# Delta-rule attention and mixture of experts on one core: the attention output formed from the solved values on VectorE, in place of a matmul on TensorE

## What was changed

The matmul outputs and ScalarE's take_ks are gone. values_left subtracts the bank of the state read directly. take_o now forms o as v + keep * w in four scalar_tensor_tensor instructions of 128 columns, one for each head, from the bank of corrected_values; keep is g beta - 1, made by the new function keep_share_pair in four small instructions for each pair of tiles, from the sums of squares ss, the inverse norms rn and beta. key_norms_pair writes its clamped sums into a buffer of its own, ssm. transpose_o and state_update have additional waits, v is held until take_o, and state_update waits for take_o, since it writes the bank that take_o reads. The lists of steps of GpSimd, ScalarE, VectorE and TensorE are laid out anew; keep_share_pair stands after sigmoid_pair in VectorE's list. Of the four lists only TensorE's is shown. The experts stage is not touched.

```diff
--- before.py
+++ after.py
@@ -192,6 +192,8 @@
         eb = sb("eb", [P, 4, H])
         ebh = sb("ebh", [P, 2, H])
         beta = sb("beta", [P, 4, H])
+        ssm = sb("ssm", [P, 4, H])
+        keep = sb("keep", [P, 4, H])
         attnT = sb("attnT", [P, 4, D])
         U = sb("U", [P, 2, D])
         Z = sb("Z", [P, 4, D])
...
@@ -403,7 +406,8 @@
             def key_scale_pair(tile):
                 m = pair_no(tile)
                 pool.wait_ge(ssm_d, m + 1)
-                pool.tensor_tensor(rn[:, both(tile), :], ss[:, both(tile), :], const("half").unsqueeze(1).to_broadcast([P, 2, H]),
+                need(pool, keep_d, m - 1)
+                pool.tensor_tensor(rn[:, both(tile), :], ssm[:, both(tile), :], const("half").unsqueeze(1).to_broadcast([P, 2, H]),
                                    ALU.pow).then_inc(rn_d, 1)
 
             def keys(tile):
...
@@ -529,7 +533,7 @@
                 act.wait_ge(h_d, n + 1)
                 need(act, kT_p, n - 1)
                 need(act, kdw_d, n - 1)
-                need(act, rn_d, pair_no(tile) - 1)
+                need(act, keep_d, pair_no(tile) - 1)
                 for i in range(H):
                     last = act.activation(k[:, b, i * P:(i + 1) * P], h[:, b, i * P:(i + 1) * P], ACT.Square,
                                           accum_out=ss[:, tile[1], i:i + 1])
@@ -551,7 +555,7 @@
             def take_v(tile):
                 n, s = no(tile), tile[1]
                 act.wait_ge(v_p, n + 1)
-                need(act, vleft_d, n - 3)
+                need(act, o_d, n - 3)
                 act.activation(v[:, s, :], first[s % 2][:, :], ACT.Copy).then_inc(v_d, 1)
 
             def exp_beta_pair(tile):
@@ -572,12 +576,6 @@
                 n, s = no(tile), tile[1]
                 act.wait_ge(Z12_p, n + 1)
                 act.activation(heads(Z[:, s, :])[lower, :, upper], halves(inv[s % 2])[lower], ACT.Copy, scale=-1.0).then_inc(Z12_d, 1)
-
-            def take_ks(tile):
-                n, b = no(tile), tile[1] % 2
-                act.wait_ge(KS_p, n + 1)
-                need(act, OT_p, n - 1)
-                act.activation(o[:, b, :], stage[b][:, :], ACT.Copy).then_inc(KS_d, 1)
 
             def take_oT(tile):
                 n, b = no(tile), tile[1] % 2
...
@@ -679,7 +675,8 @@
             def key_norms_pair(tile):
                 dve.wait_ge(ss_d, no(tile) + 2)
 
-                dve.tensor_scalar(ss[:, both(tile), :], ss[:, both(tile), :], 1e-24, None, ALU.max).then_inc(ssm_d, 1)
+                need(dve, rn_d, pair_no(tile) - 1)
+                dve.tensor_scalar(ssm[:, both(tile), :], ss[:, both(tile), :], 1e-24, None, ALU.max).then_inc(ssm_d, 1)
 
             def beta_sum_pair(tile):
                 dve.wait_ge(eb_p, no(tile) + 2)
@@ -695,10 +692,24 @@
                 dve.wait_ge(eb1_d, pair_no(tile) + 1)
                 dve.reciprocal(beta[:, both(tile), :], eb[:, both(tile), :]).then_inc(beta_d, 1)
 
+            def keep_share_pair(tile):
+
+                m = pair_no(tile)
+                dve.wait_ge(rn_d, m + 1)
+                need(dve, o_d, no(tile) - 2)
+                dve.tensor_tensor(keep[:, both(tile), :], rn[:, both(tile), :], rn[:, both(tile), :], ALU.mult).then_inc(g1_d, 1)
+                dve.wait_ge(g1_d, m + 1)
+                dve.tensor_tensor(keep[:, both(tile), :], keep[:, both(tile), :], ss[:, both(tile), :], ALU.mult).then_inc(g2_d, 1)
+                dve.wait_ge(g2_d, m + 1)
+                dve.wait_ge(beta_d, m + 1)
+                dve.tensor_tensor(keep[:, both(tile), :], keep[:, both(tile), :], beta[:, both(tile), :], ALU.mult).then_inc(g3_d, 1)
+                dve.wait_ge(g3_d, m + 1)
+                dve.tensor_scalar(keep[:, both(tile), :], keep[:, both(tile), :], -1.0, None, ALU.add).then_inc(keep_d, 1)
+
             def attention(tile):
                 n, s = no(tile), tile[1]
                 dve.wait_ge(G_p, n + 1)
-                need(dve, O_p, n - 3)
+                need(dve, U_d, n - 3)
                 dve.tensor_tensor(heads(attnT[:, s, :]), heads(first[s % 2][:, :]), decay_t[:, :, :], ALU.mult).then_inc(attnT_d, 1)
 
             def first_z(tile):
@@ -736,15 +747,22 @@
             def values_left(tile):
 
                 n, s = no(tile), tile[1]
-                dve.wait_ge(KS_d, n + 1)
+                dve.wait_ge(KS_p, n + 1)
                 dve.wait_ge(v_d, n + 1)
                 need(dve, V_p, n - 1)
-                dve.tensor_tensor(vleft[:, s % 2, :], v[:, s, :], o[:, s % 2, :], ALU.subtract).then_inc(vleft_d, 1)
+                dve.tensor_tensor(vleft[:, s % 2, :], v[:, s, :], stage[s % 2][:, :], ALU.subtract).then_inc(vleft_d, 1)
 
             def take_o(tile):
-                n, b = no(tile), tile[1] % 2
-                dve.wait_ge(O_p, n + 1)
-                dve.tensor_tensor(o[:, b, :], o[:, b, :], stage[b][:, :], ALU.add).then_inc(o_d, 1)
+
+                n, s = no(tile), tile[1]
+                b = s % 2
+                dve.wait_ge(V_p, n + 1)
+                dve.wait_ge(keep_d, pair_no(tile) + 1)
+                need(dve, OT_p, n - 1)
+                for i in range(H):
+                    last = dve.scalar_tensor_tensor(out=o[:, b, i * P:(i + 1) * P], in0=stage2[b][:, i * P:(i + 1) * P], scalar=keep[:, s, i:i + 1],
+                                                    in1=v[:, s, i * P:(i + 1) * P], op0=ALU.mult, op1=ALU.add)
+                last.then_inc(o_d, 1)
 
             def new_values(tile):
                 n, s = no(tile), tile[1]
...
@@ -1064,22 +1084,18 @@
                     last = nc.tensor.matmul(stage2[s % 2][:, col(i)], Z[:, s, col(i)], vleft[:, s % 2, col(i)], start=True, stop=True)
                 last.then_inc(V_p, 1)
 
-            def outputs(tile):
-                n, s = no(tile), tile[1]
-                pe.wait_ge(vnew_d, n + 1)
-                for i in range(H):
-                    last = nc.tensor.matmul(stage[s % 2][:, col(i)], attnT[:, s, col(i)], vnew[:, s % 2, col(i)], start=True, stop=True)
-                last.then_inc(O_p, 1)
-
             def transpose_o(tile):
                 n, b = no(tile), tile[1] % 2
                 pe.wait_ge(o_d, n + 1)
+                pe.wait_ge(vleft_d, n + 1)
                 for i in range(H):
                     last = nc.tensor.transpose(stage[b][:, col(i)], o[:, b, col(i)], ident)
                 last.then_inc(OT_p, 1)
 
             def state_update(tile):
                 n, s = no(tile), tile[1]
+                pe.wait_ge(vnew_d, n + 1)
+                pe.wait_ge(o_d, n + 1)
                 for i in range(H):
                     last = nc.tensor.matmul(stage2[s % 2][:, col(i)], kdw[:, s, col(i)], vnew[:, s % 2, col(i)], start=True, stop=True)
                 last.then_inc(S_p, 1)
@@ -1130,58 +1146,58 @@
                         step(tile, *args)
 
                 a, b = slice(0, 1), slice(1, 2)
-                each(route[a], corner_m)
-                each(scan[b], gram)
-                each(route[b], product_h, 2, 0)
-                each(route[a], read_state)
-                each(inverse[a], transpose_h)
-                each(route[b], corner_t)
-                each(place, transpose_h2)
-                each(route[a], corner_z)
-                each(route[b], corner_m)
-                each(route[b], read_state)
-                each(inverse[b], transpose_h)
-                each(place[a], logits)
-                each(scan[a], product_zu, 0)
-                each(route[b], corner_z)
-                each(scan[a], product_h, 0, 0)
-                each(place[b], logits)
-                each(route[a], corrected_values)
-                each(scan[a], product_h, 0, 1)
-                each(scan[b], product_zu, 0)
-                each(inverse[a], values)
-                each(scan[b], product_h, 0, 0)
-                each(scan[a], product_h, 0, 2)
-                each(route[a], outputs)
-                each(route[a], state_update)
-                each(scan[b], product_h, 0, 1)
-                each(scan[a], product_zu, 1)
-                each(route[b], corrected_values)
-                each(scan[a], product_h, 1, 0)
-                each(scan[b], product_h, 0, 2)
-                each(inverse[b], values)
+                each(scan[a], product_h, 1, 1)
                 each(scan[b], product_zu, 1)
-                each(scan[a], product_h, 1, 1)
-                each(inverse[a], transpose_k)
-                each(route[a], transpose_o)
-                each(route[b], outputs)
+                each(route[b], state_update)
+                each(route[b], transpose_o)
                 each(scan[a], product_h, 1, 2)
                 each(scan[b], product_h, 1, 0)
+                each(inverse[a], beta_logits)
                 each(inverse[b], transpose_k)
-                each(route[b], state_update)
-                each(route[b], transpose_o)
+                each(scan[b], product_h, 1, 1)
                 each(scan[a], product_zu, 2)
```

(160 more changed lines are left out.)

## The computation

```python
# x: layer norm of the input; per head, keys k are x over its norm, beta = sigmoid(x @ W_beta.T)
v = (x @ W_write.T) * beta;  k_beta = k * beta
A0 = jnp.tril(-(k_beta @ k.T) * L, -1);  A = solve_triangular(eye - A0, eye)
v = A @ v;  k_cumdecay = A @ (k_beta * decay_exp)
def step(S, inp):
    attn = jnp.tril((k_i @ k_i.T) * L)               # diagonal included
    v_new = v_i - kcd_i @ S
    o_i = k_i * de @ S + attn @ v_new
    S_new = chunk_total_decay * S + (k_i * dw).T @ v_new
    return S_new, o_i
# residual, then x @ W_read.T; layer norm; top 8 of 64 experts by softmax of x @ gate_w.T;
# silu(h @ w_gate) * (h @ w_up) @ w_down of each chosen expert, summed with its weight
```

## The kernel as it stood

| what | value |
|---|---|
| median of 3 runs | 5542.43 us (5533.84 to 5551.35) |
| the profiled execution's own time | 5530.75 us |
| its span | 5529.0 us |
| mean granted TensorE clock | 0.984 of full speed |
| TensorE matmul busy | 5325.6 us (96%) |
| VectorE busy | 2197.3 us (40%) |
| ScalarE busy | 1949.8 us (35%) |
| GpSimd busy | 3188.7 us (58%) |

### Its profile

The page is one execution under the profiler, slowest core; times in us unless marked ns, Lnnn a source line. Parts: engine busy times, 40 slices in busy tenths (PEclk is TensorE's granted clock), DMA queues, the critical chain, the costliest instruction groups (busy, mean ns, idle before and its releaser), DMA issues.

```text
span 5529.0 us, 146113 instructions
## 1 busy us (share of the span) xinstructions
PE 5325.6 (96%) x39556; PEld 4855.5 (88%) x39557; DVE 2197.3 (40%) x5031; ACT 1949.8 (35%) x3966; POOL 3188.7 (58%) x2320
## 2 busy tenths in 40 slices
PE   7999999999959999999999999999999999999998
PEld 6888888888849999999999999999999999999998
DVE  5888877777742222222222222222222222222222
ACT  3333333333223333333333333333333333333333
POOL 4677777777754555555555555555555545555554
PEclk9999999999979999999999999999999999999999
DMA  2111111011025554555554554555555455445544
GB/s 84 36 36 37 36 36 36 27 36 35 29 68 123 111 109 107 123 111 116 115 112 105 125 110 104 124 112 109 118 112 110 108 123 108 108 108 123 111 107 105
DMA packets 258359, 504.77 MB, mean 91 GB/s; under 512 B 118402, under 2 KB 118659, under 8 KB 249412
## 3 DMA queue, kind: packets, MB, share of 16 engines
q0 software_dynamic: 138640, 287.15, 27.7%
q1 hardware_dynamic: 119476, 214.36, 11.8%
HBM read 319.88 MB, written 181.48 MB: 91 GB/s over the span
## 4 chain that ended last, share of the span: by engine, by line
PE 69%; DMA 1%; issue 0%; ACT 0%; ACTq 0%; DVE 0%; SPq 0%; POOLq 0%; POOL 0%
PE bank L1597 21%; PE bank L1599 20%; PE bank L1598 20%; PE bank L1591 4%; PE bank L1618 3%; DMA out<-y,slot_b 0%; DMA raw<-in_w_experts 0%; DMA slot_b<-slots 0%; DMA xg<-h_rows,slot_b 0%; ACT whi L1523 0%; DVE wlo L1395 0%; ACTq L1529 0%; POOLq L1495 0%; POOL out L1488 0%; ACTq L1530 0%
## 5 line engine op out<-in xcount | busy, mean ns | idle before, releaser
L1597 PE MATMUL bank<-whi,xhi 128*128 x4352 | 1514.1, 348 | 11.0 <-issue 6.4
L1598 PE MATMUL bank<-wlo,xhi 128*128 x4352 | 1467.0, 337 | 0.0
L1599 PE MATMUL bank<-whi,xlo 128*128 x4352 | 1466.9, 337 | 0.0
L1488 POOL DMA_INDIRECT out<-y,slot_b x544 | 859.6, 1580 | 919.7 <-DMA out<-y,slot_b 585.7
L1481 POOL DMA_INDIRECT xg<-h_rows,slot_b x549 | 545.2, 993 | 867.1 <-DMA slot_b<-slots 317.8
L1410 DVE TENSOR_TENSOR hm<-sg,bank 128x384 f32<-128x384 f32 x544 | 301.4, 554 | 1610.3 <-ACT sg L1549 1610.3
L1597 PEld LDWEIGHTS bank<-whi,xhi 128*128 128x128 f32 x4352 | 817.3, 188 | 31.2 <-issue 25.3
L1415 DVE TENSOR_TENSOR hlo<-bank,hhi 128x384 fp32r<-128x384 f32 x544 | 303.4, 558 | 1302.1 <-ACT hhi L1554 1302.1
L1598 PEld LDWEIGHTS bank<-wlo,xhi 128*128 128x128 f32 x4352 | 818.2, 188 | 0.0
L1599 PEld LDWEIGHTS bank<-whi,xlo 128*128 128x128 f32 x4352 | 816.4, 188 | 0.0
L1560 ACT ACTIVATE y<-bank,slot_b 128x512 f32<-128x512 f32 x544 | 374.9, 689 | 1104.5 <-PE bank L1599 995.7
(11 more groups left out here) (213 smaller groups left out, 7560.5 us busy)
## 6 DMA issues: line engine op xcount, KB each, us to landing
raw<-in_w_experts SPq DMA_DIRECT2D x66, 2304.0 KB, 10.0
x<-in_x SPq DMA_DIRECT2D x64, 256.0 KB, 2.6
out<-x SPq DMA_DIRECT2D x64, 256.0 KB, 3.1
h_rows<-h SPq DMA_DIRECT2D x64, 256.0 KB, 2.0
slot_b<-slots SPq DMA_DIRECT2D x549, 1.0 KB, 1.7
xg<-h_rows,slot_b POOLq DMA_INDIRECT x549, 3.8
out<-y,slot_b POOLq DMA_INDIRECT x544, 4.7
slots<-pay,posi POOLq DMA_INDIRECT x512, 2.1
```

The source lines that it names most:

```text
L1488: pool.indirect_dma_start(out_d, bass.IndirectOffsetOnAxis(ap=slot_b[:, j, 0:1], axis=0), y[:, j % 4, :], None, compute_op=ALU.add).then_i ...
L1597: nc.tensor.matmul(out, hi, w_hi[:, bass.ds(at, width)], start=start, stop=False)
L1598: nc.tensor.matmul(out, hi, w_lo[:, bass.ds(at, width)], start=False, stop=False)
L1599: return nc.tensor.matmul(out, lo, w_hi[:, bass.ds(at, width)], start=False, stop=stop)
```

## Forecast, written ahead of the run

The prediction took TensorE to set the pace in attention, with the experts stage untouched: 64 us saved by the removed product, a quarter lost to new waits, so 5542 - 48 = 5494 us, range 5455 to 5530 us.

## On the chip

New time over old: 0.9825, so faster.

The kernel after takes 5445.14 us (5441.45 to 5448.07, 4 runs) where the kernel before takes 5541.45 us: a ratio of 0.9825, 95% interval 0.9808 to 0.9842. Run again beside the later experiments it took 5434.13 us, ratio 0.982 (0.980 to 0.984).

The account below looks back on a forecast made before the run.

Parts of the forecast that it names:

- TensorE sets the pace of the attention stage: Attention stage: TensorE is busy 285 of 300 us, VectorE 237 and 234, ScalarE about 104.
- The product takes 1.0 us for a tile, so 64 us: TensorE, attention tiles: the product of attn and v_new goes, 1.0 us each, giving 64 us back over 64 tiles.
- A quarter of it is lost to new waits: Attention stage: a quarter of the 64 us goes to new waits between TensorE and VectorE, leaving 48 us.
- VectorE's added work of 1.1 us for a tile: VectorE, attention tiles: output instructions add 0.68 us, four small ones 0.4 us; busy 87% where it was 79%.
- The strongest rival: Attention stage: VectorE keeps its idle time, 1.1 us a tile lengthens the period, 5612 us; slower had chance 0.08.
- the shorter chain lets the order be tighter: Attention stage: the removed chain (copy, subtract, product, add) becomes shorter and allows a tighter order; no size given.

## Afterwards

### Why the prediction was wrong: the order of work had no term in its sum

The kernel became 96 us faster (5541 to 5445 us, ratio 0.9825, interval 0.9808 to 0.9842), where 48 us were forecast. The main cause has two halves of about equal size. Forming the output on VectorE, with TensorE's product gone, gives 43 us by itself: with the old order of steps the kernel took 5490 us beside 5533 (ratio 0.9919). The new order of steps on top of that gives some 50 us more (ratio 0.9825, and 0.982 when run again), and the attention stage ends 56 us earlier by it in the traces. The same comes out from the other side: with the whole change made but the product still computed by TensorE, the kernel took 5478 us beside 5533, 54 us less for a TensorE that has as many matmuls as before. The forecast priced the first half alone.

Step by step (a slot is one round of the schedule, in which each phase works on two tiles; it takes 46.24 us in the kernel before and 44.02 us in the kernel after, at full clock):

- TensorE sets the pace of the attention stage: right. With the product computed again, a slot grew from 44.02 to 45.12 us, while VectorE's and ScalarE's busy times did not grow (38.0 and 37.5 us, 15.6 and 15.6 us).
- The product takes 1.0 us for a tile, so 64 us: right as time on TensorE (its busy time in a slot fell by 1.9 us with the product gone in the old order), but that is not what it is worth. In the old order 1.5 us came back of 2.0 for a slot, and in the new order it is 1.1 us, because TensorE has 1.7 us of waits in a slot there, and the product fills some of them.
- A quarter of it is lost to new waits: this share was taken from no row, and by luck it has the right size for the old order, 1.5 of 2.0 us. There TensorE's idle time rose from 2.4 to 2.8 us in a slot.
- VectorE's added work of 1.1 us for a tile: right in the parts. The output's four instructions take 4 x 333 ns where one took 678, and keep takes 849 ns for a pair, together 1.08 us for a tile. Its share of time came out at 86%, 257 of 300 us, where 87% was forecast, and this is luck: other instructions of VectorE became shorter (the last section has them), so that its busy time in a slot rose by 0.5 us and not by the 2.2 us of the new work. The strongest rival, that VectorE's idle time stays and its added work lengthens the period, did not happen: VectorE's idle time in an undisturbed slot went from 8.8 to 6.0 us.
- The step that failed: the sum stopped at the product. It kept the old stage for all the rest. The prediction says in words that the shorter chain lets the order be tighter, but gives that no term, though the steps' places in four lists were new; the runs showed some 50 us for it. It also passed over a number in the very rows that it took the busy times from, a granted clock of 0.97: slots with a lower clock took 28 us of the stage beyond their undisturbed length.

How the order's part is made up was read from the slots. From the formula alone in the old order to the kernel after, the attention stage ends 56 us earlier. Of these 21 us are slots in which the clock fell (six at 48.28 in place of 44.74 us, none after), 20 us the shorter slot at full clock (28 x 0.72), 10 us the earlier start and 5 us the end. Not every execution is free of falls: in the second profile of the kernel after one fall touched two neighbouring slots, which together took 1.4 us more.

That idle pieces of TensorE bring the fall about is shown by the run that only filled them. In the kernel before TensorE stands idle in five pieces of 0.27 to 0.56 us, from 774 to 782 us, and then runs at 0.50 of its clock until about 788.7 us. Such stretches stand in 13 of 28 slots, which together take 28 us more than undisturbed ones. With 19 transposes in a slot put into these places, read by nobody, the clock stayed at 1.00 in every full slot and the kernel took 5491 us in place of 5533; 13 us of that is a slot that was also 0.48 us shorter at full clock. But the pieces are not enough for a fall: the slot ahead of the one described has the same five at the same places, and its clock stays at 1.00. The kernel after waits in fewer places: TensorE's waits in one undisturbed slot there are these three.

```profile
822.78 0.66 PE L1120 MATMUL bank<-cst,h 128*128 128x128 f32 x4 [0.37 <-ACT h L529]
826.64 0.68 PE L1023 MATMUL bank<-ZT,U 64*64 64x64 f32 x16 [0.79 <-DVE ZT L726]
862.25 0.68 PE L1034 MATMUL bank<-Zc,zuT 64*64 64x64 f32 x16 [0.53 <-DVE zuT L731]
```

This agrees with what the Trainium skill says of another kernel on the page "TensorE: Matmul & The Clock Gate", in the section "A second HAM failure mode: psum-queue depth-cycling": frequent micro-idles between groups of matmuls can make the clock swing between half and full rate, with throughput lost although the single matmul at full clock is no slower.

What stays open: which of the moved steps shortened the slot at full clock and the start. No run moved one step alone, and none had the new order with the old formula, so it is not shown that the order would be worth as much without the shorter chain of the new formula. In which slots the clock falls stays open too. And the clock's part and the rest of the order's part were parted by arithmetic on slots, not by a run that has one without the other at no cost.

### What to carry to other kernels

Where the granted clock of the pacing engine is below 1.00 in a stage, cut the stage into its periods and look at the clock of each: the periods with a lower clock are a cost of their own, and the waits ahead of the fall are the suspects, which a run with these waits filled can test. A matmul taken off the pacing engine is worth the busy time that goes with it less the idle time that its neighbours then show, here 0.75 of its length in one order and 0.55 in the other. A change that brings a new order of steps has two prices; give the order one, even if only as a wider range upwards.

### What the runs showed that was not expected

Neither the length nor the number of the pauses says by itself whether the clock falls. In the kernel after, TensorE idles 1.90 us in one piece in the slot from 729.7 to 775.8 us, and the clock stays at 1.00 in that slot:

```profile
756.17 0.66 PE L982 MATMUL bank<-cst,k 128*128 128x128 f32 x4 [1.90 <-POOL k L416]
```

In the kernel before, the longest of the five pieces ahead of a fall to half the clock is 0.56 us, and in the slot ahead the same five bring no fall. In the second profile of the kernel after, TensorE had been busy without a pause for some 35 us when one piece of 1.47 us came, and from about 863.5 to 866.9 us the clock was at 0.50. The piece, and then the two slots that the fall touches:

```profile
862.51 0.68 PE L1034 MATMUL bank<-Zc,zuT 64*64 64x64 f32 x16 [1.47 <-DVE zuT L731]
```

```profile
819.12:864.68 45.56, 42.92 (x542) 36.96 (x540) 39.52 (x117) 16.45 (x53) 35.92 (x36) 0.99 0.11 37
864.68:908.52 43.84, 43.23 (x542) 37.48 (x541) 37.37 (x114) 14.75 (x47) 34.74 (x34) 0.97 0.13 39
```

Small instructions of VectorE became several times shorter. In the kernel before the payload's product (16 columns) runs while GpSimd multiplies, and ends with it. Timeline, first VectorE and then GpSimd:

```profile
219.30 1.24 DVE L820 TENSOR_TENSOR pay<-top,tsum 128x16 f32<-128x16 f32 x1
```

```profile
218.91 1.60 POOL L442 TENSOR_TENSOR Z<-U,cst 128x512 f32<-128x512 f32 x1
```

In the kernel after it runs between two GpSimd instructions and takes 0.17 us:

```profile
830.30 0.17 DVE L838 TENSOR_TENSOR pay<-top,tsum 128x16 f32<-128x16 f32 x1
```

With the update of tok (678 to 169 ns) and sel (1004 to 207 ns) that is 2.4 us less in a slot, against 0.78 us more for the two first_z (417 to 808 ns) and 0.69 us for the addition in sigmoid_pair (162 to 851 ns). With these and smaller differences VectorE's busy time rose by 0.5 us in a slot, not by the 2.2 us of the new work. The place in the list is not what decides: with the new formula in the old order tok took 169 ns and sel 208 ns, the payload's product 692 ns, and the conversion into posi 702 ns where it takes 171 ns in the kernel before. The Trainium skill, page "GPSIMD Engine Reference", section "Specifications", says of GpSimd's SBUF interfaces that they are shared with VectorE, with contention for VectorE instructions that have two SBUF inputs or run in a 2-port mode; the product above has two SBUF inputs, and its 1.24 and 0.17 us agree with that. No run here moved only such an instruction.
